# Attention turns: row maxima spread over more steps, normalized rows made in step 12, and two heads to a product in the block with shared keys

## What was changed

The A pieces, two a step in steps 0 to 7 before, are placed by a list: in layer 1 (2, 2, 2, 1, 1, 1, 2, 2, 2, 1) over ten steps, in layers 2 and 3 (2, 2, 2, 2, 2, 2, 2, 1, 1) over nine. The maxima are turned in the step behind the last piece (10 and 9, 8 before). The second half of the tail's turning back goes from step 9 to 8, and in layer 1 the turned output from 11 to 10. VectorE makes the normalized rows of b+3 in step 12 of turn b, where it made those of b+2 at its start. In layer 1 the front parts stand one or two steps earlier, and a logits step holds two heads against one half of the 256 shared keys (one product of 512 columns), where it held one head against both halves (two of 256).

```diff
@@ -321,7 +321,7 @@
 
     shared_kv = layer == 1
     KH = 1 if shared_kv else HEADS
-    FRONT_AT = {1: {0: "xT", 2: "qp", 3: "kvp", 4: "sc", 8: "ohT", 10: "mkv"},
+    FRONT_AT = {1: {0: "xT", 1: "qp", 2: "kvp", 3: "sc", 6: "ohT", 8: "mkv"},
                 2: {0: "xT", 2: "qp"},
                 3: {0: "xT", 2: "qp", 9: "v"}}[layer]
     PROLOGUE = {1: [(0, "xT"), (0, "qp"), (0, "kvp"), (1, "xT"), (0, "sc"), (1, "qp"), (0, "ohT"), (1, "sc"), (0, "mkv"),
@@ -331,9 +331,11 @@
     Q_BY_VECTOR = 0 if shared_kv else 2
     KP_AT = 13
     PV_AT = {2: 3, 6: 0, 10: 1, 14: 2}
-    TAIL_AT = {9: "back1", 11: "oT", 14: "pr"}
-    A_AT = [range(2 * s, 2 * s + 2) for s in range(8)] + [range(0)] * 8
-    NM_AT, SUMS0_AT, SUMS1_AT, BACK0_AT = 8, 11, 2, 13
+    TAIL_AT = {8: "back1", 10 if shared_kv else 11: "oT", 14: "pr"}
+    A_IN = (2, 2, 2, 1, 1, 1, 2, 2, 2, 1) if shared_kv else (2, 2, 2, 2, 2, 2, 2, 1, 1)
+    A_AT = [range(sum(A_IN[:s]), sum(A_IN[:s + 1])) for s in range(HEADS)]
+    NM_AT, SUMS0_AT, SUMS1_AT, BACK0_AT = len(A_IN), 11, 2, 13
+    NORMAL_AT = 12
 
     def fills_of(b):
         out = []
@@ -651,9 +653,14 @@
                 n = HEADS * b + h
                 if n >= RING0:
                     pe.wait_ge(exp_done, n - RING0 + 1)
-                for m in range(TT):
-                    mm = pe.matmul(PS[:, n % RING0, m * S:(m + 1) * S], K[b % BUFS][:, 0 if shared_kv else h, m * P:(m + 1) * P],
-                                   Q[b % BUFS][:, h, :], start=True, stop=True)
+                if shared_kv:
+                    first, m = 2 * (h // 2), h % 2
+                    mm = pe.matmul(PS[:, n % RING0, :], K[b % BUFS][:, 0, m * P:(m + 1) * P],
+                                   Q[b % BUFS][:, first:first + 2, :].rearrange("r h l -> r (h l)"), start=True, stop=True)
+                else:
+                    for m in range(TT):
+                        mm = pe.matmul(PS[:, n % RING0, m * S:(m + 1) * S], K[b % BUFS][:, h, m * P:(m + 1) * P],
+                                       Q[b % BUFS][:, h, :], start=True, stop=True)
                 mm.then_inc(logits_done, 1)
 
             def pv(b, quad):
@@ -777,7 +784,11 @@
                 act.wait_ge(logits_done, n + 1)
                 if n >= 8 and n % QUAD == 0:
                     act.wait_ge(pv_done, (n - 8) // QUAD + 1)
-                act.activation(probs[:, h % 8, :, :].rearrange("p m s -> p (m s)"), PS[:, n % RING0, :], ACT.Exp).then_inc(exp_done, 1)
+                if shared_kv:
+                    first, m = 2 * (h // 2) % 8, h % 2
+                    act.activation(probs[:, first:first + 2, m, :], PS[:, n % RING0, :].rearrange("p (h l) -> p h l", h=2), ACT.Exp).then_inc(exp_done, 1)
+                else:
+                    act.activation(probs[:, h % 8, :, :].rearrange("p m s -> p (m s)"), PS[:, n % RING0, :], ACT.Exp).then_inc(exp_done, 1)
 
             def take_sums(b, half):
                 act.wait_ge(pv_done, 4 * b + 2 * half + 2)
@@ -901,13 +912,12 @@
                 if name == "qp" and b < Q_BY_VECTOR:
                     split_q(b)
             norm_some(dve, st, X, work, CARRIED * TT, B * TT)
+            wait_filled(dve, 1, "xT")
+            normal(dve, X, work, 2, xn, xn_ready)
             for i in range(16):
                 row_max(0, i)
             split_max(0)
             for b in range(B + 1):
-                if b + 2 < B:
-                    wait_filled(dve, b + 1, "xT")
-                    normal(dve, X, work, b + 2, xn, xn_ready)
                 for s in range(HEADS):
                     if b >= 1 and s in TAIL_AT:
                         if TAIL_AT[s] == "back1":
@@ -926,6 +936,9 @@
                         front(b + 2, FRONT_AT[s])
                     if b + 1 < B and s == NM_AT:
                         split_max(b + 1)
+                    if b + 3 < B and s == NORMAL_AT:
+                        wait_filled(dve, b + 2, "xT")
+                        normal(dve, X, work, b + 3, xn, xn_ready)
                     if b < B and s == BACK0_AT:
                         attended(b, 0)
 
```

## What the kernel has to compute

```python
qp = einsum('bld,ed->ble', layernorm(x), Wq)
idx = argmax(einsum('bld,bmd->blm', qp, ctx), axis=-1)
mk, mv = split(einsum('bld,ed->ble', take_along_axis(ctx, idx[..., None], axis=1), Wkv), 2, axis=-1)
attn = softmax(einsum('bhld,bmd->bhlm', heads(qp), mk) / sqrt(16), axis=-1)
x = x + einsum('bld,ed->ble', merge(einsum('bhlm,bmd->bhld', attn, mv)), Wc)
```

## Where the time went without the edit

| | before |
|---|---|
| median of 3 runs (lowest, highest) | 1956.78 us (1951.56, 1961.11) |
| the profiled execution's own time | 1955.56 us |
| its span in the profile | 1953.8 us |
| TensorE busy | 1542.6 us, 79% |
| VectorE busy | 1062.5 us, 54% |
| ScalarE busy | 642.6 us, 33% |
| exponentials (line 780) | 384, 601 ns mean |
| row maxima (line 860) | 384, 682 ns mean |

### Its profile

How to read it: one execution, slowest core, us unless ns; L and a number is a source line. 1 busy time by engine, 2 the same in 40 slices (tenths; PEclk the granted TensorE clock), 3 DMA queues, 4 the chain that set the end, 5 groups by cost and what they waited for, 6 DMA issues and landing times. The chain is left out here.

```text
span 1953.8 us, 28180 instructions
## 1 busy us (share of the span) xinstructions
PE 1542.6 (79%) x10400; PEld 1072.2 (55%) x10400; DVE 1062.5 (54%) x2610; ACT 642.6 (33%) x1208; POOL 567.4 (29%) x636
## 2 busy tenths in 40 slices
PE   5777767748999768788798688877987888768994
PEld 4556547745555435554686355555664555464552
DVE  6766747765445465564535656657336656462223
ACT  4433444301111123435132154541411444412331
POOL 7777777100000222120010344300003333004552
PEclk9876777659999878999699699987996999958997
DMA  6444436220000232320300554410105545081225
GB/s 185 122 134 136 128 111 180 64 70 1 0 1 1 37 53 35 47 44 11 114 1 22 111 104 95 83 51 16 55 25 113 111 85 98 12 292 57 79 80 167
DMA packets 145307, 153.01 MB, mean 78 GB/s; under 512 B 18540, under 2 KB 126101, under 8 KB 142101
## 3 DMA queue, kind: packets, MB, share of 16 engines
q1 hardware_dynamic: 128276, 105.05, 23.2%
q0 software_dynamic: 16896, 46.16, 8.1%
HBM read 123.87 MB, written 26.54 MB: 77 GB/s over the span
## 5 line engine op out<-in xcount | busy, mean ns | idle before, releaser
L780 ACT ACTIVATE a_probs<-banks 128x512 f32<-128x512 f32 x384 | 219.0, 601 | 236.8 <-PE banks L655 231.7
L1713 POOL DMA_INDIRECT m_rows<-in_L_xattn_rpe,m_idx x258 | 264.0, 1023 | 80.2 <-issue 77.4
L860 DVE TENSOR_REDUCE a_row_max<-banks 128x2 f32<-128x512 f32 x384 | 239.4, 682 | 84.9 <-PE banks L634 84.6
L634 PE MATMUL banks<-a_k_stack,a_q_stack 96*128 96x256 bf16 x768 | 149.0, 305 | 58.9 <-DMA a_k_stack<-a_k_parts_dram 40.5
L543 POOL MEMSET a_v<- 128x1536 f32 (+1 forms) x3 | 2.9, 979 | 582.6 <-POOLq L67 582.6
L655 PE MATMUL banks<-a_q_stack,a_k_stack 99*128 99x256 bf16 x768 | 143.9, 283 | 14.3 <-DMA a_q_stack<-a_neg_max_parts 12.2
L1804 PE MATMUL banks<-all_ident,m_rows 128*128 128x128 f32 x516 | 92.3, 336 | 65.2 <-DMA m_rows<-in_L_xattn_rpe,m_idx 63.7
L634 PEld LDWEIGHTS banks<-a_k_stack,a_q_stack 96*128 96x128 bf16 x768 | 62.1, 103 | 137.4 <-DVE a_row_max L860 60.4
L1804 PEld LDWEIGHTS banks<-all_ident,m_rows 128*128 128x128 f32 x516 | 76.1, 177 | 74.4 <-DMA m_rows<-in_L_xattn_rpe,m_idx 71.5
L675 PE MATMUL banks<-a_probs,a_v 128*32 128x256 f32 x1536 | 113.6, 417 | 2.1 <-ACT a_probs L780 2.1
L1942 ACT ACTIVATE m_rowsT<-banks 128x1024 f32<-128x1024 f32 (+2 forms) x66 | 66.3, 1005 | 141.9 <-PE banks L1804 141.9
(11 more groups left out here) (402 smaller groups left out, 3128.6 us busy)
## 6 DMA issues: line engine op xcount, KB each, us to landing
m_decay<-m_neg_running_max SPq DMA_DIRECT2D x24, 512.0 KB, 5.5
a_k_stack<-a_k_parts_dram SPq DMA_DIRECT2D x96, 128.0 KB, 4.6
a_q_parts_dram<-a_q_parts SPq DMA_DIRECT2D x24, 384.0 KB, 2.7
a_q_stack<-a_q_parts_dram SPq DMA_DIRECT2D x64, 128.0 KB, 5.4
f_w_w<-in_L_ffn_w SPq DMA_DIRECT2D x32, 256.0 KB, 5.9
a_q_stack<-a_q_parts_dram SPq DMA_DIRECT2D x16, 384.0 KB, 4.8
a_k_parts_dram<-a_k_parts SPq DMA_DIRECT2D x16, 384.0 KB, 2.8
m_rows<-in_L_xattn_rpe,m_idx POOLq DMA_INDIRECT x258
```

The lines of the kernel that those rows point to most:

```text
L634: mm = pe.matmul(ps[:, j * S:(j + 1) * S], Q[b % BUFS][0:ROWS, h + j, t * P:(t + 1) * P], K[b % BUFS][0:ROWS, 0 if shared_kv else h + j, : ...
L780: act.activation(probs[:, h % 8, :, :].rearrange("p m s -> p (m s)"), PS[:, n % RING0, :], ACT.Exp).then_inc(exp_done, 1)
L860: dve.tensor_reduce(MX[:, t, h:h + 2], bank(b, ("A", i)).rearrange("p (h m) -> p h m", h=2), AX.X, ALU.max).then_inc(emptied(b, ("A", i)), 1)
L1713: pool.indirect_dma_start(out=rows[:, i % RING, j, :], out_offset=None, in_=io["L0_xattn_rpe"], in_offset=bass.IndirectOffsetOnAxis(ap=idx ...
```

## Forecast, written ahead of the run

The prediction bounded layer 1's gain by TensorE's wait before the score pieces, 21.0 us over six turns. It summed 14 us there and 4 us in layers 2 and 3 to 18 us, giving 1938 us, range 1924 to 1954 us.

## Timing with the edit

The edit saved 0.62% of the run time.

The changed kernel takes 1945.29 us (median of 5 runs, 1941.04 to 1947.36). Its ratio to the kernel before is 0.9938, with a 95% interval of 0.9914 to 0.9962: some 12 us faster.

A forecast was written before the change was run, and what follows sets the result against it.

The forecast's parts named there:

- The loop through the shared keys in layer 1: Layer 1 attention: a turn's way from first score pieces to landed key stack gets 2.3 us shorter, six times, 14 us.
- The first part: Layer 1 loop, first score pieces to the shared keys' products: 17.5 us in place of 19.8 us.
- the second part: Layer 1 loop, shared keys' products over the GpSimd cast to the landed key stack: left alone at 11.1 us.
- The two heads in one product: Layer 1 logits: one product of 512 columns for two of 256 streams as many columns, counted as nothing.
- Layers 2 and 3 were to win 4 us: Attention, layers 2 and 3: rows leave the turn's start, maxima spread; 0.3 us in each of some 13 turns.
- The spread of the maxima in layers 2 and 3: Maxima over nine steps instead of eight should let TensorE wait less; part of the 0.3 us a turn.
- The way to a slower kernel: Three attention blocks: maxima turned later reach next logits late, about 1 us in each of 20 turns, 1976 us.
- the forecast gain of 18 us: Whole kernel: 14 us from layer 1's loop and 4 us from layers 2 and 3.

## Afterwards

### Why the total came out near the forecast and its parts did not

The change made the kernel 0.62% faster (ratio 0.9938, interval 0.9914 to 0.9962; 1945.3 us after 1956.8). The main cause is the place of one piece of work: in layers 2 and 3 VectorE now makes the normalized rows of the sequence two turns ahead, which TensorE turns at the start of a turn, in step 12 of the turn before and not at that start. With that alone put back at the start, the kernel took 1954.96 us, ratio 0.9999, and the attention blocks of layers 2 and 3 grew by 17.2 us. The prediction of 1938 us had the direction right, and 1945.3 us lies in its range, but it had the gain in the wrong block.

*The loop through the shared keys in layer 1 was to win 14 us.* This step failed. The prediction split the 30.9 us turn into the way from the first score pieces (the products whose row maxima VectorE takes) to the products that make the shared keys (19.8 us) and the way from there to the landed key stack (11.1 us), and said that the change shortens the first to 17.5 us and leaves the second alone. The first part came out near that: 17.1 to 18.7 us in five turns, 18.0 us in the mean. What failed is that the second part would be left alone: it took 14.1 to 15.3 us in the same turns. The sync engine issues the maxima of the next sequence and then the store of the key parts, in that order. Before, the maxima were issued some 5 us ahead of the keys' end, and the store left 0.02 us after it. The change brings the keys forward and the maxima back, so the keys are ready first (824.16 us, maxima 825.07 us in one turn), and the store leaves only at 826.92 us, 2.76 us late; in the six turns it was 2.4 to 3.8 us late. The maxima's new place is not needed for that: with the spread of the maxima taken back in layer 1 alone the store was still 1.45 us late, and the block took 285.6 us. Layer 1 took 286.2 us in place of 279.8 us. With the store alone put ahead of the maxima it took 271.7 us, and the kernel 1930.68 us, ratio 0.9883 (0.9862 to 0.9904). So, by one profile each, the late store cost 14.5 us, and without it the change wins 8.1 us in layer 1 against the kernel before; the two ratios, 0.9883 and 0.9938, put the late store at some 11 us, give or take 6. Not all of the second part came back so: it took 12.5 us in one turn, as the reads of the key stack still stood behind the maxima. The order of the queue stood in the text of the kernel; the prediction described the second part by its durations and didn't ask what the change does to what stands ahead of it.

A longer wait could cost more than itself. After 3.92 us of standing still one turn of layer 1 ran its first 6.4 us at a granted clock of 0.51 (1.00 is 2.4 GHz, 0.50 is 1.2 GHz), and the query product took 3.53 us; before the change a turn had a granted clock of 0.76 over its first 7.0 us after 2.92 us, and the query product took 1.89 us. Over the first 6.4 us of each of six turns the clock was 0.50 to 0.53 in four and 0.73 or 0.74 in two after the change; before it was 0.52 in one, 0.73 in four and 1.00 in one. Of the changed turns, the three that began at 0.50 to 0.53 and went on to the keys' products reached them in 18.5 to 18.7 us, the two at 0.73 or 0.74 in 17.1 and 17.3 us. The Trainium skill, in "TensorE: Matmul & The Clock Gate", section "HAM oscillation — how this bites in real kernels", tells of a kernel that waits for a DMA in every round of its loop and starts each round at the lower clock; the trace agrees for four of the six turns after the change, with 0.50 to 0.53.

*The two heads in one product were to count for nothing.* This holds as far as the ratios tell: with one head a product in layer 1 the kernel took 1944.87 us, ratio 0.9941 against 0.9938. In one profile layer 1 was 2.7 us shorter so, and a small cost of the wide product is not excluded.

*Layers 2 and 3 were to win 4 us.* They won 17.6 us (239.9 to 236.1 us and 245.3 to 231.4 us). The term was mis-sized: the prediction saw VectorE lose 0.73 us of rows and the maxima spread, and allowed 0.3 us a turn for both. What counted was TensorE's wait for these rows. It takes its products in program order, so the turning of the rows held up all that stood behind it: 1.75 us in seven of the twelve turns that had rows to turn, 14.6 us in all over the two blocks, and none of it was left after the change. In four of the eight turns with a wait of 1.75 us or more the granted clock was 0.73 over the 6.4 us behind it, in the other four it stayed at 1.00. With only the rows moved, four turns of layer 2 took 94.02 us in place of 101.32 us, at a clock of 1.00 in place of 0.93; TensorE's busy time on the same 676 products fell from 84.89 to 79.71 us, which puts, as an estimate, some 5 of these 7.3 us on the clock and the rest on waits. The Trainium skill, in "TensorE: Matmul & The Clock Gate", section "Step-by-step: what each phase is for", says that only weight loads are pulled ahead and products stay in program order; the trace agrees: in one turn of layer 3 the next logits started at 1586.54 us, behind the rows' turning at 1586.04 us, though the logits before them had run at 1583.26 us and ScalarE had taken those by 1584.76 us.

*The spread of the maxima in layers 2 and 3* won time in layer 3 and lost some in layer 2. With the spread taken back there and the rows in step 12 kept, the kernel took 1948.79 us, ratio 0.9974 (0.9958 to 0.9991), and the two blocks 13.5 us less than before, of the 17.6 us: layer 3 took 239.1 us in place of 231.4 us, layer 2 232.6 us in place of 236.1 us. The spread without the rows won nothing in sum over the two blocks, by one profile. What it wins in layer 3 is a wait: TensorE stood 1.38 us in each turn before it could turn the last maxima, 11.1 us over the block. Turned a step later, they come behind the value products, which layer 3 alone has there, and 3.0 us of that wait are left. In layer 2 the wait went from 11.0 to 12.6 us; what else made that block longer with the spread is open.

*The way to a slower kernel* that the prediction named, maxima that come too late for the next turn's logits, showed only a little: TensorE's wait for them in layer 1 (700 to 900 us) was 5.2 us before and 8.1 us after, with the first turn's 5.2 us in both, where 20 us over the three blocks had been priced.

So it was luck that the forecast gain of 18 us (14 and 4) came near the measured 11.5 us: two errors offset each other, as layer 1 lost 6.4 us and layers 2 and 3 won 17.6 us.

### What to carry to other kernels

When work in a loop is brought forward, look at each in-order queue on its way, and ask what stands ahead of it there after the move: a DMA whose data are ready waits for one whose data are not. Price a producer by the wait that the consumer's engine has for it, read on that engine in each stage that the change touches, and not by its own duration: 0.73 us of rows held up 1.75 us of TensorE and its clock. Where three stages share one function, put a query to each of them.

### What the runs showed of the hardware

A short wait in a dense stretch could be followed by a lower clock: after 1.75 us at the start of one turn of layer 3 the granted clock was 0.73 over the next 6.4 us. So it was in four of the eight turns of layers 2 and 3 with such a wait; in the other four it was 1.00. The cost of a longer one was uneven: of two turns of layer 1 that had waited 4.08 and 3.92 us, the first ran its first 7.2 us at 0.77 and the second its first 6.4 us at 0.51. Windows of the kernel before at the start of that turn of layer 3:

```profile
1586.00:1592.40 6.40, 6.25 (x40) 3.97 (x41) 3.75 (x6) 2.28 (x4) 0.00 (x0) 0.73 0.81 157
```

Windows of the changed kernel, first of the two turns of layer 1:

```profile
768.80:776.00 7.20, 7.17 (x48) 5.21 (x48) 3.12 (x5) 2.77 (x5) 1.25 (x2) 0.77 0.00 1
```

In the changed layer 1 the issue of the same six reads of the key stack took 2.63 or 2.64 us in five turns and 3.98 us in one, so an issue has no fixed price either.
